# Moving the zero fills of a mixture's slot table from one stage to another

### Which function is being tuned?

```python
x = x + _layernorm(_L0_attn_ref(_layernorm(x), ...))   # attention a
x = x + _layernorm(_L0_ffn_ref(_layernorm(x), ...))    # mixture b: 32 experts, 6 per token
x = x + _layernorm(_L1_attn_ref(_layernorm(x), ...))   # attention c
x = x + _layernorm(_L1_ffn_ref(_layernorm(x), ...))    # attention d, then mixture e: 8 experts, 2 per token
```

### What was edited?

The sixteen fills of `h_slots` leave the dispatch (four) and the block loop (twelve), and with them the waits for them. Attention c gets one fill for each quad, on the same queue of SyncE, between the placing of the next quad's maxima and the load of q and k. The last two fills go out together. The tile of zeros moves along; GpSimd clears it at the start of attention c.

```diff
-def narrow_attention(c, name, q_parts, k_parts, qs, ks, loaded, vals, out, causal):
+def narrow_attention(c, name, q_parts, k_parts, qs, ks, loaded, vals, out, causal, h_slots=None):
...
+        if h_slots is not None:
+            zero, zero_ready, filled = sb("zero", [P, 1, D]), sem("zero"), sem("filled")
...
+                def fill(part):
+                    if h_slots is not None:
+                        n = h_slots.shape[0] // NQUAD
+                        sp.dma_start(h_slots[bass.ds(part * n, n), :].rearrange("(p i) d -> p i d", p=P),
+                                     zero[:, :, :].to_broadcast([P, n // P, D])).then_inc(filled, 16)
...
+                if h_slots is not None:
+                    sp.wait_ge(zero_ready, 1)
                 with sp.Fori(0, B - 1) as b:
                     for s in range(BQ):
                         n = BQ * b + s
                         place_maxima(n + 1, (s + 1) % 4)
+                        fill(n)
                         sp.wait_ge(cols_done, 16 * n + 16)
                         load_quad(sp, qs[s], ks[s], q_parts, k_parts, n + 4, loaded[s])
                 for s in range(BQ - 1):
                     place_maxima(NQUAD - BQ + s + 1, s + 1)
+                    fill(NQUAD - BQ + s)
+                fill(NQUAD - 1)
+                if h_slots is not None:
+                    sp.wait_ge(filled, 16 * NQUAD)
...
             def _(g):
+                if h_slots is not None:
+                    g.memset(zero[:, :, :], 0.0).then_inc(zero_ready, 1)
...
@@ output_and_dispatch @@
-                sp.wait_ge(cleared, 1 + NQ + 1)
                 for b in range(B):
                     sp.wait_ge(h_turned, b + 1)
...
-                    n = ROWS // FILLS
-                    sp.dma_start(h_slots[b * n:(b + 1) * n, :].rearrange("(p i) d -> p i d", p=P), zero[:, :, :].to_broadcast([P, n // P, D])
-                                 ).then_inc(filled, 16)
...
-                sp.wait_ge(filled, 16 * B)
...
-                g.memset(zero[:, :, :], 0.0).then_inc(cleared, 1)
...
@@ relu2_blocks @@
-                def fill(part):
-                    n = ROWS // FILLS
-                    sp.dma_start(h_slots[bass.ds(part * n, n), :].rearrange("(p i) d -> p i d", p=P), zero[:, :, :].to_broadcast([P, n // P, D])
-                                 ).then_inc(filled, 16)
-
                 for i in range(RING):
                     load(0, i, False)
                 with sp.Fori(1, ROUNDS) as m:
                     for i in range(RING):
                         load(m, i, True)
-                    fill(m + 3)
                 load(ROUNDS, 0, True)
-                sp.wait_ge(filled, 16 * (ROUNDS - 1))
```

More of the change, by code:

```diff
@@ L1073, in link, with output_and_dispatch @@
         self.v.wait_ge(self.sem, self.n)
-def output_and_dispatch(c, name, a, iota, before, attended, z, zero, weights0, h_rows, h_slots, block_expert, block_start):
+def output_and_dispatch(c, name, a, iota, before, attended, z, weights0, h_rows, block_expert, block_start):
     nc = c.nc
@@ L1082, in output_and_dispatch @@
     CHUNK = E0 // WG
-    FILLS = 16
     with ExitStack() as ctx:
@@ L1126, in output_and_dispatch @@
         up_done, relu_ready, act_ready, down_done, z_ready = (sem(n) for n in ("up", "relu", "act", "down", "z"))
-        cleared, marked, rows_ready, pads_ready, padded, filled = (
-            sem(n) for n in ("cleared", "marked", "rows", "pads", "padded", "filled"))
+        cleared, marked, rows_ready, pads_ready, padded = (
+            sem(n) for n in ("cleared", "marked", "rows", "pads", "padded"))
         landed = [sem(f"landed{i}") for i in range(NQ)]
@@ L1211, in ranks @@
                     if b == 0:
-                        pe.wait_ge(cleared, NQ + 2)
+                        pe.wait_ge(cleared, NQ + 1)
                     else:
@@ L1552, in _, with relu2_blocks @@
                     squares(b)
-def relu2_blocks(c, name, weights0, h_rows, y_rows, h_slots, zero, block_expert, block_start):
+def relu2_blocks(c, name, weights0, h_rows, y_rows, block_expert, block_start):
     nc = c.nc
@@ L1580, in relu2_blocks @@
         h_in, y_sent = [sem(f"h_in{i}") for i in range(RING)], [sem(f"y_sent{i}") for i in range(3)]
-        tr_done, hT_ready, w_ready, up_done, relu_ready, act_ready, down_done, y_ready, dest_ready, filled = (
-            sem(n) for n in ("tr", "hT", "w", "up", "relu", "act", "down", "y", "dest", "filled"))
+        tr_done, hT_ready, w_ready, up_done, relu_ready, act_ready, down_done, y_ready, dest_ready = (
+            sem(n) for n in ("tr", "hT", "w", "up", "relu", "act", "down", "y", "dest"))
         tr, ph, py = c.bank[0:2], c.bank[2:4], c.bank[4:6]
@@ L2652, in build @@
             z0 = stage.enter_context(nc.sbuf_tensor("b_z", [P, NT, D], F32))
-            zero = stage.enter_context(nc.sbuf_tensor("b_zero", [P, 1, D], F32))
             w0 = stage.enter_context(nc.sbuf_tensor("b_weights", [P, E0, WC0 + D], F32))
             b_expert, b_start = (stage.enter_context(nc.sbuf_tensor(f"b_block_{n}", [P, BLOCKS0], I32)) for n in ("expert", "start"))
-            output_and_dispatch(c, "b_in", a, iota, before, attended, z0, zero, w0, h_rows, h_slots, b_expert, b_start)
-            relu2_blocks(c, "b_moe", w0, h_rows, y_rows, h_slots, zero, b_expert, b_start)
+            output_and_dispatch(c, "b_in", a, iota, before, attended, z0, w0, h_rows, b_expert, b_start)
+            relu2_blocks(c, "b_moe", w0, h_rows, y_rows, b_expert, b_start)
             combine_rows(c, "b_out", y_rows, z0)
@@ L2669, in build @@
             narrow_projection(c, "c_in", a["c_wqk"], a["c_wv"], None, None, lambdas, q_parts, k_parts, qs, ks, a["minus_ones"], loaded, vals)
-            narrow_attention(c, "c_att", q_parts, k_parts, qs, ks, loaded, vals, attended, False)
+            narrow_attention(c, "c_att", q_parts, k_parts, qs, ks, loaded, vals, attended, False, h_slots)
             narrow_output(c, "c_out", attended, a["c_wout"], None, 1.0 - LAMBDA_INIT)
```

### Where does the old version spend its time?

How to read it: one execution, slowest core, us unless ns; L and a number is a source line. 1 busy time by engine, 2 the same in 40 slices (tenths; PEclk the granted TensorE clock), 3 DMA queues, 4 the chain that set the end, 5 groups by cost and what they waited for, 6 DMA issues and landing times. The chain is left out here.

```text
span 2320.7 us, 38724 instructions
## 1 busy us (share of the span) xinstructions
PE 1790.5 (77%) x11186; PEld 1356.2 (58%) x11186; DVE 1450.7 (63%) x3103; ACT 1096.0 (47%) x2502; POOL 882.6 (38%) x980
## 2 busy tenths in 40 slices
PE   5799854338885086998588779999979849999970
PEld 2455443227764052333466557777759849999970
DVE  4567355704433867883778657777755358888855
ACT  1166523325553114886200057777755337777740
POOL 2134325737665620000155557777750410000015
PEclk9789767669998587998799889999999969999995
DMA  3423143657774542220234523222237245555523
GB/s 124 140 72 86 35 136 129 204 180 234 240 235 140 214 142 84 74 71 11 81 99 118 146 92 106 98 95 106 90 120 248 82 186 211 224 210 197 215 86 97
DMA packets 155389, 316.60 MB, mean 136 GB/s; under 512 B 22976, under 2 KB 83912, under 8 KB 149649
## 3 DMA queue, kind: packets, MB, share of 16 engines
q1 hardware_dynamic: 136064, 272.43, 35.2%
q0 software_dynamic: 15264, 34.00, 4.1%
q10 hardware_dynamic: 3968, 9.05, 1.3%
HBM read 200.69 MB, written 130.42 MB: 143 GB/s over the span
## 5 line engine op out<-in xcount | busy, mean ns | idle before, releaser
L565 POOL TENSOR_SCALAR d_att_probs<-d_att_probs,d_att_rinv 128x128 f32<-128x128 f32 (+3 forms) x256 | 276.4, 1085 | 116.7 <-DVE d_att_rinv L576 115.7
L463 PE MATMUL wide<-d_att_k,d_att_q 128*128 128x128 f32 (+3 forms) x512 | 183.8, 442 | 16.1 <-DMA d_att_k<-k_dram 16.1
L2459 PE MATMUL wide<-e_moe_hT_high,e_moe_w_high 128*128 128x256 f32 x644 | 183.5, 285 | 11.6 <-DVE e_moe_w_low L2529 11.6
L1741 POOL DMA_INDIRECT y_rows<-b_moe_y,b_moe_dest x158 | 155.6, 985 | 94.0 <-DVE b_moe_y L1716 43.9
L516 ACT ACTIVATE d_att_probs<-wide,d_att_nmax 128x128 f32<-128x128 f32 (+3 forms) x256 | 136.4, 533 | 113.2 <-DVE d_att_nmax L571 113.2
L2459 PE MATMUL wide<-e_moe_hT_low,e_moe_w_high 128*128 128x256 f32 x644 | 183.3, 285 | 0.0
L2459 PE MATMUL wide<-e_moe_hT_high,e_moe_w_low 128*128 128x256 f32 x644 | 183.2, 285 | 0.0
L2592 POOL DMA_INDIRECT e_out_got<-y_slots,e_pos x32 | 32.2, 1005 | 393.8 <-PEq L2586 384.6
L918 DVE TENSOR_REDUCE c_att_rmax<-wide 128x2 f32<-128x1024 f32 x128 | 152.6, 1220 | 22.5 <-PE wide L695 21.8
L2529 DVE TENSOR_TENSOR e_moe_w_low<-e_moe_w,e_moe_w_high 128x768 fp32r<-128x768 f32 x161 | 151.2, 953 | 19.7 <-ACT e_moe_w_high L2489 17.2
L834 ACT ACTIVATE c_att_probs<-bank 128x512 f32<-128x512 f32 x256 | 135.0, 597 | 43.2 <-PE bank L736 43.0
(11 more groups left out here) (413 smaller groups left out, 5432.5 us busy)
## 6 DMA issues: line engine op xcount, KB each, us to landing
e_moe_w<-in_e_w SPq DMA_DIRECT2D x23, 2688.0 KB, 9.9
b_moe_h<-h_rows SPq DMA_DIRECT2D x79, 264.0 KB, 3.1
h_slots<-b_zero SPq DMA_DIRECT2D x16, 1280.0 KB, 7.3
q_dram<-d_in_rot SPq DMA_DIRECT2D x64, 256.0 KB, 3.5
d_att_q<-q_dram SPq DMA_DIRECT2D x16, 1024.0 KB, 5.1
o_dram<-d_att_o SPq DMA_DIRECT2D x64, 256.0 KB, 2.0
d_out_oT<-o_dram SPq DMA_DIRECT2D x32, 512.0 KB, 5.6
b_out_got<-y_rows SPq DMA_DIRECT2D x16, 768.0 KB, 6.1
```

What stands on the lines that cost most here:

```text
L463: nc.tensor.matmul(stile[qt], qs[s][:, u, qt * P:(qt + 1) * P], ks[s][:, 0, 0:w], start=True, stop=False)
L565: g.tensor_scalar(tile, tile, rinv[:, j, qt:qt + 1], None, ALU.mult).then_inc(scaled, 1)
L1741: g.indirect_dma_start(y_rows[:, :], bass.IndirectOffsetOnAxis(ap=dest[i % 3][:, q:q + 1], axis=0), ys[i % 3][:, q, :], None, bounds_check ...
L2459: mm = nc.tensor.matmul(ph[f % 4][:, i * SLOTS:(i + 1) * SLOTS], up[x][:, k, i, f * P:(f + 1) * P], hT[s][y][:, k, :], start=(n == 0), sto ...
```

### How fast was the old version?

| what | value |
|---|---|
| median of 3 runs | 2318.14 us (2306.81 to 2319.43) |
| the profiled execution | 2322.54 us, span 2320.7 us |
| TensorE busy | 1790.5 us, 77% of the span |
| VectorE busy | 1450.7 us, 63% |
| ScalarE busy | 1096.0 us, 47% |
| GpSimd busy | 882.6 us, 38% |
| DMA | 316.60 MB, mean 136 GB/s |

### Faster or slower?

Faster: a run takes 0.74% less time than it did.

| | before | after |
|---|---|---|
| median | 2315.67 us (5 runs, 2306.81 to 2319.43) | 2294.26 us (5 runs, 2293.41 to 2294.93) |
| ratio of the runs | | 0.9926, 95% interval 0.9907 to 0.9945 |
| the profiled execution | 2322.54 us, span 2320.7 us | 2294.93 us, span 2293.2 us |
| first to last indirect store of the block loop | 742.5 - 519.6 = 222.9 us | 720.0 - 517.2 = 202.8 us |
| first score product to last exponential of attention c | 1087.7 - 882.4 = 205.3 us | 1064.9 - 859.5 = 205.4 us |

The kernel is faster by about 21 us by the medians. The spans of the two profiled executions differ by 27.5 us, because the execution profiled before took 6.9 us more than the median (2322.54 against 2315.67 us). Of the 27.5 us, 20.1 lie between the first and the last indirect store. Attention c, which took the fills over, is as long as it was.

The account below looks back on a forecast made before the run. The prediction took GpSimd's indirect stores, 1.29 us apart, to bound the first mixture's block loop. From 2318.1 us it took 20.5 for the loop's gaps and added 1 for the second attention: 2298.6, stated as 2298.5 us, between 2286 and 2310.

Parts of the forecast that it names:

- The size: First mixture's block loop: without fills, rounds fall from 17.2 us to GpSimd's 15.5 us, saving 12 x 1.7 = 20.5 us.
- the cause of the gap: Block loop, some 7 us after a fill: VectorE waits 3.73 us for an earlier store, then GpSimd 1.92 us for VectorE.
- The four fills of the dispatch: Dispatch: SyncE issues these fills behind weights only needed later, so moving them was counted as nothing.
- The second attention: One fill per quad may delay the next load up to 4.2 us; little reaches TensorE, 1 us allowed with the memset.
- The strongest way to a slower kernel: Second attention: loads behind fills delay TensorE in whole, 12 x 4.2 = 50 us, giving 2348 us; slower chance 0.03.

### Why was the prediction right, and where a step of it failed?

The main cause, shown: moving the twelve zero fills out of the first mixture's block loop closes one gap per round in GpSimd's indirect stores. The loop went from 222.9 to 202.8 us. With these twelve alone moved, the kernel took 2292.0 us, 21.6 us below the kernel before beside it; the full change gave 21.4 us (2315.7 to 2294.3). It is the fill in one piece that does the harm: with the same bytes left in the loop, but each fill cut into five pieces, the loop took 202.7 us.

- **The size.** The prediction said that GpSimd sets the pace of the loop at 1.29 us per store, that each of twelve rounds is 1.7 us too long, and that 20.5 us would go. 20.1 us went, and GpSimd's idle time beyond 0.30 us between two stores fell from 20.6 us to 0.3 us. Predicted were 2298.5 us; measured were 2294.3 us, and the ratio 2298.5 / 2318.1 = 0.9915 lies within the measured interval of 0.9907 to 0.9945.
- **The step that failed is the one on the cause of the gap:** that it is VectorE's wait for an earlier store to land before it reuses one of three result buffers. This is half of it. A fill delays loads as well as stores, and TensorE waits for the load behind the fill at the same moment: 12 times, 29.3 us in all, in the kernel before. Four combinations, with all fills left in the loop, show it: as it was, 222.9 us; with six result buffers in place of three, so that VectorE waits for no store, 220.0 us; with each block's load issued three blocks sooner, so that TensorE waits for no load, 220.6 us; with both, 202.7 us. Either wait alone holds GpSimd almost as long as both. With both edits VectorE does wait for stores again, up to 5.2 us, but it is up to six buffers ahead, and GpSimd's idle time beyond 0.30 us is 0.02 us in all. The prediction read the wait that ended 0.16 us later in the trace (573.69 us), and not the one beside it (573.53 us). It did fear a load that stands behind a fill, but only in the second attention. The sum was right all the same, because it was taken from the round's length and not from a wait, and moving the fill takes its delay out of both; so its closeness says nothing for the cause that was named.
- **The four fills of the dispatch** were counted as nothing. That was right: with them put back the time was 2292.0 us.
- **The second attention** was allowed 1 us for one fill per quad. It took 205.4 us after and 205.3 before. The prediction feared loads up to 4.2 us late; the loads of q landed in 2.9 us (median) in place of 2.1 and in 4.1 at most in place of 2.8, and no engine waited for them. The strongest way to a slower kernel, 50 us from late loads, did not come about.
- **TensorE's clock is not the cause.** Its granted clock was 0.90 in most rounds before and 1.00 after. But in the window from 651.0 to 668.2 us before it was 1.00, with a stall of 2.33 us for a load in it, and GpSimd still had a gap of 1.50 us. With the loads issued sooner and nothing else changed the clock was 1.00 from 557 to 574 us, and the gap there was 1.55 us. What the lower clock adds in the other rounds is not isolated.
- **What stays open.** The profiled executions also differ by 27.5 - 20.1 = 7.4 us outside the loop, 2.4 us of it ahead of the first store and 5.0 behind the last. The medians, which differ by 21.4 us, don't show it. Outside the loop the profiled execution of before spent 2099.6 us, that of after 2092.1, and the eight of the experiments 2086.7 to 2096.7. So differences of this size come without the full change, and this one is not put down to it.

That the fill delays a load behind it on the same queue agrees with the Trainium skill, "DMA: Bandwidth & Descriptors", section "Queues, rings and completion order", by which each DMA engine consumes the descriptors of a queue in ring order: before, a load issued 2.0 us behind a fill was waited for until 6.1 us after its issue. The loads of its buffer landed in 6.0 us in the median, those of the other buffers whose landing the trace tells in 3.0 to 3.1. But order alone isn't it: with the fills on ScalarE's queue loads still took up to 6.4 us, and the loop fell only to 217.3 us.

### What carries over to other kernels?

When a background transfer shares the DMA engines with a pipeline, look at the longest delay that one piece of it puts on the others, and compare it with the lead of each ring of buffers that waits for a DMA, loads and stores both. The average load of the engines (0.77 in a round here) says little: for 6 us behind a fill it was 1.07 (1 is all 16 engines busy). Before a wait is taken for the cause, look for others that end within a microsecond of it: easing one gave 2 to 3 us of 20 here, easing both gave all. And a wait is a cost only where the engine that sets the pace runs short: VectorE waited longer for stores after the change than before. There were three remedies of about the same worth: move the fills to a stage with slack (2294.3 us), cut them into pieces of 256 KB (2290.9 us), or lengthen the lead of both rings (2290.8 us). The Trainium skill, "DMA: Bandwidth & Descriptors", section "Rules for kernel authors", wants at least 1 MiB per DMA for the most bandwidth; the fills had 1280 KB, and in this loop, which needed short delays and not a fast fill, five pieces were the better choice.

### What did the runs show of the hardware?

- A stall of TensorE can cost more than its own length: right after one of 2.29 us four products took 1.76 and 1.91 us before the change, where they take 1.03 us otherwise. The granted clock from 574.5 to 577.0 us was 0.50, the lower level of 1.2 GHz. It does not always fall: after a stall of 2.33 us that ended at 659.98 us it stayed at 1.00.
- More than 234 GB/s could be had in a round of the loop: 271 GB/s with the fills in pieces, and 286 GB/s in a window of 17.2 us with loads three blocks sooner and six result buffers. For 6 us behind a fill the kernel before moved 362 GB/s.
- After the change GpSimd issued 158 indirect stores in a row 1.29 us apart, 0.985 us for each and 0.30 us between two.
- The kernel before scatters: 16 runs of it lay between 2296.8 and 2322.4 us, and seven runs beside them with six result buffers and sooner loads between 2288.7 and 2294.8 us. Ten runs with sooner loads alone, which have the gaps too, stayed within 7.4 us (2306.3 to 2313.7). The reason stays open.
